# Factors of the second attention spread and applied by GpSimd per four tiles, expert up-projections issued three ahead, routing counts by matmuls, split parts stored once

### What is the reference?

```python
x = L0_attn_x                                              # [2, 1024, 128], float32
x = x + ln(attention0(ln(x)))    # 16 heads of 64, causal softmax
x = x + ln(experts(ln(x)))       # 8 experts, top 2, capacity 1.25, 128 -> 256 -> gelu -> 128
x = x + ln(attention1(ln(x)))    # 16 heads of 8, rotary, causal; scores that are exactly 0 are masked too
x = x + ln(ternary_ffn(ln(x)))   # 128 -> 512 -> relu^2 -> 128

# attention1, per head
scores = where(scores * mask == 0, -inf, scores * mask)
attn = softmax(scores); out = attn @ v

# experts: rank of a token among those sent to the same expert
rank = arange(A) - starts[se]; keep = rank < cap
```

### What does the change do?

Second attention: the sums of four tiles (16 steps) are inverted together; GpSimd spreads them, TensorE transposes them in a round of their own ("F") in one of the three pT banks, ScalarE copies them out, and GpSimd multiplies four tiles of the output at once. VectorE only copies the values out of PSUM. Experts: hT has four buffers and up-projections go three experts ahead; those of experts 0 and 1 stand between the transposes and the logits of the norm stage, and those of expert 2 before the counts. The running count of earlier tiles is no longer made by 15 dependent VectorE additions; 15 more matmuls add it up. Split parts: queries are stored once (3 stores, not 9) and loaded three times, keys are stored in five places; the stores are issued after experts E+3 and E+4 (positions E+5, E+6 of the loop), not at the last one.

```diff
+AHEAD = 3
+CHUNK = 4
+FACTORS_AT = 21
-STORED = 16 * (PARTS * PARTS + PARTS)
+STORED = 16 * (PARTS + 2 * PARTS - 1)
@@ plan of the second attention
+                for q in range(self.chunks):
+                    if step == CHUNK * heads * q + FACTORS_AT:
+                        self.add(step, "F", q, ["act"])
@@ tiles
-        hT = at(0, "hT", [P, 2, FC0, S])
+        hT = at(0, "hT", [P, AHEAD + 1, FC0, S])
-        den = sb("den", [P, 4, HPG])
-        rden = sb("rden", [P, 2, HPG])
+        den = sb("den", [P, 2, CHUNK, HPG])
+        rden = sb("rden", [P, 2, CHUNK, HPG])
-        split_q = nc.dram_tensor("split_q", (HEADS, PARTS, PARTS, DH1, T), BF16, kind="Internal").ap()
-        split_k = nc.dram_tensor("split_k", (HEADS, PARTS, DH1, T), BF16, kind="Internal").ap()
+        split_q = nc.dram_tensor("split_q", (HEADS, PARTS, DH1, T), BF16, kind="Internal").ap()
+        split_k = nc.dram_tensor("split_k", (HEADS, 2 * PARTS - 1, DH1, T), BF16, kind="Internal").ap()
@@ SyncE
+            for m in range(2, AHEAD + 2):
+                next_up(m)
             for m in range(2, B * E):
-                if m == B * E - 1:
-                    store(0, (0,))
-                    store(1, (0,))
...
+                if m + AHEAD < B * E:
+                    next_up(m + AHEAD)
                 sp.wait_ge(down_done, (m - 1) * (S // BANK))
...
+                if m == E + 5:
+                    store(0, range(PARTS))
+                if m == E + 6:
+                    store(1, range(PARTS))
@@ GpSimd
+            def spread_sums(q):
+                pool.wait_ge(sums_inverted, q + 1)
...
+                pool.tensor_copy(
+                    spread1[q % 2].rearrange("p t (h w) -> p t h w", h=HPG),
+                    rden[:, q % 2, :, :].rearrange("p t (h o) -> p t h o", o=1).to_broadcast([P, CHUNK, HPG, P // HPG]))\
+                    .then_inc(sums_spread, 1)
+            def normalise(q):
...
+                values = attn1T[:, b, c, first * P:(first + CHUNK) * P]
+                pool.wait_ge(A[1]["cp_act"], plan.side_copied("F", q))
+                pool.wait_ge(A[1]["n"], CHUNK * (q + 1))
+                pool.tensor_tensor(values, values, factor1[q % 2], ALU.mult).then_inc(normed, 1)
@@ ScalarE
-                act.wait_ge(a["o"], g + 1)
-                nc.scalar.copy(rs[:, g % 2, :], pO[:, P:2 * P]).then_inc(a["rs"], 1)
+                        if what == "F":
+                            if args >= 2:
+                                act.wait_ge(normed, args - 1)
+                            nc.scalar.copy(factor1[args % 2], pT[r % TBANKS][:, :]).then_inc(a["cp_act"], 1)
@@ VectorE
-                        dve.wait_ge(a["rs"], g + 1)
-                        nc.vector.tensor_tensor(put(*plan.order[g]), pO[:, 0:P], rs[:, g % 2, :], ALU.mult).then_inc(a["n"], 1)
+                    nc.vector.tensor_copy(put(*plan.order[g]), pO[:, 0:P]).then_inc(a["n"], 1)
-                    nc.vector.reciprocal(rden[:, g % 2, 0:plan.heads], den[:, g % 4, 0:plan.heads]).then_inc(a["rd1"], 1)
+                    nc.vector.reciprocal(rden[:, q % 2, :, :], den[:, q % 2, :, :]).then_inc(sums_inverted, 1)
-            nc.vector.memset(before[:, 0, :], 0.0).then_inc(r_, 1)
-            for n in range(1, NT):
-                dve.wait_ge(r_, 7 + n)
-                nc.vector.tensor_tensor(before[:, n, :], before[:, n - 1, :], sel0[:, n - 1, :], ALU.add).then_inc(r_, 1)
@@ TensorE
-                    pe.wait_ge(a["rd"], g + 1)
-                    nc.tensor.transpose(pO[:, P:2 * P], rdb[:, g % 2, :], ident)
+                            elif what == "F":
+                                pe.wait_ge(sums_spread, args + 1)
+                                for t in range(CHUNK):
+                                    m = nc.tensor.transpose(pT[r % TBANKS][:, t * P:(t + 1) * P], spread1[args % 2][:, t, :], ident)
+            tokens(2)
+            for u in range(3):
+                pe.wait_ge(yn_ready[1], u + 1)
+                up_unit(0, u)
+            logits(2)
+            pe.wait_ge(yn_ready[1], NB)
+            up_unit(0, 3)
+            up_unit(1, 0)
+            up_unit(1, 1)
+            tokens(3)
+            up_unit(1, 2)
+            up_unit(1, 3)
+            logits(3)
...
+            up(2)
+            pe.wait_ge(r_, 8)
             nc.tensor.matmul(bank[5][:, 0:NT * E], upperb[:, :], selb[:, :, :], start=True, stop=False, skip_group_check=True)
-            nc.tensor.matmul(bank[5][:, 0:NT * E], onesb[:, :], beforeb[:, :, :], start=False, stop=True).then_inc(rank_done, 1)
+            for n in range(1, NT):
+                m = nc.tensor.matmul(bank[5][:, n * E:NT * E], onesb[:, :], selb[:, 0:NT - n, :],
+                                     start=False, stop=(n == NT - 1), skip_group_check=True)
+            m.then_inc(rank_done, 1)
...
-                if m + 1 < B * E:
-                    up(m + 1)
+                if m + AHEAD < B * E:
+                    up(m + AHEAD)
```

More of the change, by code:

```diff
@@ L112, in __init__ @@
         self.at_step = [[] for _ in range(self.n + 8)]
+        self.chunks = 0 if project else len(self.order) // CHUNK
         self.copied = {"act": 0, "dve": 0}
@@ L148, in side, with chunk @@
         return next(r for r, (w, a, _) in enumerate(self.rounds) if (w, a) == (what, args))
+    def chunk(self, q):
+        c, b, _ = self.order[CHUNK * q]
+        first = min(qt for _, _, qt in self.order[CHUNK * q:CHUNK * (q + 1)])
+        return c, b, first
     def side_copied(self, what, args):
@@ L221, in build @@
         yn = at(136, "yn", [P, 2, TPB, D])
-        hT = at(0, "hT", [P, 2, FC0, S])
+        hT = at(0, "hT", [P, AHEAD + 1, FC0, S])
         acc = at(32, "acc", [P, NT, D])
         wgT = at(40, "wgT", [E, T])
-        router = at(48, "router", [P, 8, NT, E])
-        lg, ex, top, before, wgt, sel0, sel1, keep = (router[:, n, :, :] for n in range(8))
+        router = at(48, "router", [P, 7, NT, E])
+        lg, ex, top, wgt, sel0, sel1, keep = (router[:, n, :, :] for n in range(7))
         idx = at(52, "idx", [P, NT, 8], U32)
         selb = at(53, "selb", [P, NT, E], BF16)
-        beforeb = at(54, "beforeb", [P, NT, E], BF16)
         attn1T = at(0, "attn1T", [P, B, G1, S])
         V1 = at(32, "V1", [P, NT, P])
-        Zb = at(40, "Zb", [P, NMASK, S], BF16)
+        Zb = [at(40 + 2 * n, f"Zb{n}", [P, S], BF16) for n in range(NMASK)]
         Sm = at(46, "Sm", [P, NMASK, S])
@@ L302, in build @@
         rsb0 = wq_t[:, :, :].rearrange("p t f -> p (t f)")
-        split_q = nc.dram_tensor("split_q", (HEADS, PARTS, PARTS, DH1, T), BF16, kind="Internal").ap()
-        split_k = nc.dram_tensor("split_k", (HEADS, PARTS, DH1, T), BF16, kind="Internal").ap()
+        spread1 = [wo0s[:, CHUNK * s:CHUNK * (s + 1), :] for s in range(2)]
+        factor1 = [w1s[:, :, :].rearrange("p s f -> p (s f)"), w2s[:, :, :, :].rearrange("p s c d -> p (s c d)")]
+        split_q = nc.dram_tensor("split_q", (HEADS, PARTS, DH1, T), BF16, kind="Internal").ap()
+        split_k = nc.dram_tensor("split_k", (HEADS, 2 * PARTS - 1, DH1, T), BF16, kind="Internal").ap()
         factors = nc.dram_tensor("factors", (CH0 * B, HPC, S), F32, kind="Internal").ap()
@@ L364, in split_step_of @@
         def split_step_of(i, j):
-            return 2 * j + i + 1 if i < 2 else 2 * i + j + 1
+            return 2 * i + j + 1
         def down_bank(m, j):
@@ L484, in store, with next_up @@
                         sp.wait_ge(part_v, split_step_of(i, 1))
[L485 removed]
+                    for to in [split_q[:, k, :, cols]] if i % 2 == 0 else [split_k[:, n, :, cols] for n in range(k, 2 * PARTS - 1, PARTS)]:
                         sp.dma_start(to, part_of(i)[:, k, :]).then_inc(part_stored, 16)
[L488 to L499 removed]
+            def next_up(m):
+                sp.wait_ge(up_done, (m - 1) * per_batch)
+                sp.dma_start(w1s[:, m % 2, :], w1[m % E, :, :]).then_inc(ld_w1[m % 2], 16)
+            for m in range(2, AHEAD + 2):
+                next_up(m)
+            for m in range(2, B * E):
+                if m + AHEAD < B * E:
+                    next_up(m + AHEAD)
+                sp.wait_ge(down_done, (m - 1) * (S // BANK))
+                sp.dma_start(w2s[:, m % 2, :, :], w2[m % E, :, :].rearrange("(c p) d -> p c d", p=P)).then_inc(ld_w2[m % 2], 16)
+                if m == E + 5:
+                    store(0, range(PARTS))
+                if m == E + 6:
+                    store(1, range(PARTS))
             def stacks(half):
@@ L506, in stacks @@
                 heads, cols = slice(g * HPG, (g + 1) * HPG), slice(b * S, (b + 1) * S)
[L507 to L512, removed]
+                q_rows = split_q[heads, :, :, cols].rearrange("h i d s -> (i d) h s")
+                for r in range(PARTS):
+                    rows = slice(r * PARTS * DH1, (r + 1) * PARTS * DH1)
+                    k_rows = split_k[heads, r:r + PARTS, :, cols].rearrange("h j d s -> (j d) h s")
```

(136 more changed lines are left out.)

47 lines of the change are left out of this document (21 added, 26 removed).

### What did one profiled run look like?

The page is one execution under the profiler, slowest core; times in us unless marked ns, Lnnn a source line. Parts: engine busy times, 40 slices in busy tenths (PEclk is TensorE's granted clock), DMA queues, the critical chain, the costliest instruction groups (busy, mean ns, idle before and its releaser), DMA issues.

```text
span 1206.8 us, 27934 instructions
## 1 busy us (share of the span) xinstructions
PE 1097.1 (91%) x10106; PEld 833.2 (69%) x10106; DVE 850.5 (70%) x2462; ACT 810.4 (67%) x1911; POOL 384.0 (32%) x373
## 2 busy tenths in 40 slices
PE   5999999999999999999799996898888888888866
PEld 3787878887878888789577664666566556556635
DVE  6655656565656565665533646999999999999964
ACT  3666676666666676660333453899889989989943
POOL 1984655646454555513100214262000000000033
PEclk8999999999999999999799996999999999999989
DMA  6222222223223232200101135041210202200001
GB/s 165 60 71 64 68 63 69 54 64 85 61 71 78 71 79 71 71 19 20 42 27 35 36 109 96 2 119 33 45 40 7 45 3 45 39 8 6 2 6 36
DMA packets 35322, 62.88 MB, mean 52 GB/s; under 512 B 4810, under 2 KB 18146, under 8 KB 35186
## 3 DMA queue, kind: packets, MB, share of 16 engines
q1 hardware_dynamic: 35186, 61.09, 20.6%
HBM read 27.39 MB, written 7.47 MB: 29 GB/s over the span
## 4 chain that ended last, share of the span: by engine, by line
PE 58%; DVE 17%; issue 11%; ACT 6%; POOL 5%; DMA 2%; SPq 1%; ACTq 0%; POOLq 0%; DVEq 0%
PE pT L1325 13%; PE pO L1248 12%; PE pS L1286 11%; DVE Zb L1009 9%; PE pS L1392 5%; DVE Sm L1024 3%; PE pT L1196 3%; PE pT L1405 3%; ACT probs L787 3%; PE pS L1360 2%; PE pT L1200 2%; ACT PT L767 1%; PE pS L1491 1%; DVE stats L876 1%; POOL Kl L606 1%
## 5 line engine op out<-in xcount | busy, mean ns | idle before, releaser
L1325 PE MATMUL pT<-cst,probs 128*128 128x128 f32 x2304 | 366.4, 285 | 50.2 <-ACT probs L787 47.5
L1325 PEld LDWEIGHTS pT<-cst,probs 128*128 128x128 f32 x2304 | 255.3, 142 | 143.8 <-ACT probs L787 97.1
L787 ACT ACTIVATE probs<-probs,nmax 128x128 f32<-128x128 f32 (+7 forms) x256 | 198.6, 776 | 130.3 <-DVE nmax L1019 129.2
L767 ACT COPY PT<-pT 128x512 f32<-128x512 f32 (+3 forms) x576 | 263.4, 481 | 15.1 <-PE pT L1325 13.9
L1019 DVE CUSTOM_DVE_ANT_0 probs<-pS,causal_wide 128x128 f32<-128x128 f32 (+7 forms) x256 | 192.0, 750 | 91.0 <-PE pS L1286 83.4
L1248 PE MATMUL pO<-PT,V 128*64 128x128 f32 (+1 forms) x4608 | 231.3, 278 | 1.9 <-DVE attnT L978 1.1
L787 ACT ACTIVATE probs<-Sm,nmax 128x128 f32<-128x128 f32 (+7 forms) x256 | 199.5, 779 | 45.6 <-DVE nmax L1024 40.1
L1248 PEld LDWEIGHTS pO<-PT,V 128*64 128x64 f32 (+1 forms) x4608 | 180.3, 114 | 34.6 <-issue 19.6
L1009 DVE TENSOR_SCALAR Zb<-pS 128x128 bf16<-128x128 f32 (+7 forms) x256 | 192.8, 753 | 14.8 <-PE pS L1292 14.6
L1024 DVE CUSTOM_DVE_ANT_0 Sm<-pS,Zb 128x128 f32<-128x128 f32 (+7 forms) x256 | 193.3, 755 | 4.5
L563 POOL TENSOR_TENSOR rstd<-rstd,power 128x4 f32<-128x4 f32 x32 | 32.7, 1021 | 498.6 <-DVE rstd L883 498.6
(11 more groups left out here) (196 smaller groups left out, 1356.0 us busy)
## 6 DMA issues: line engine op xcount, KB each, us to landing
wq_t<-factors SPq DMA_DIRECT2D x32, 256.0 KB, 4.0
Qs<-Ql SPq DMA_DIRECT2D x30, 256.0 KB, 3.8
Kh<-Kh SPq DMA_DIRECT2D x30, 256.0 KB, 3.6
Kl<-Kl SPq DMA_DIRECT2D x30, 256.0 KB, 4.6
split_q<-parts SPq DMA_DIRECT2D x18, 256.0 KB, 3.2
KS<-split_k SPq DMA_DIRECT2D x24, 192.0 KB
QS<-split_q SPq DMA_DIRECT2D x8, 512.0 KB
w1s<-in_w SPq DMA_DIRECT2D x16, 128.0 KB, 2.3
```

Of the source, the lines that this page charges most:

```text
L767: nc.scalar.copy(PT[:, g % 2, h, k0 * P:(k0 + nk) * P], pT[r % TBANKS][:, 0:nk * P])\
L787: nc.scalar.activation(probs[:, i % NPROB, 0:n], src[:, 0:n], ACT.Exp, bias=nmax[:, i % 4:i % 4 + 1], scale=-1.0, accum_out=total).then_in ...
L1325: m = nc.tensor.transpose(pT[r % TBANKS][:, kt * P:(kt + 1) * P], probs[:, item % NPROB, (k0 + kt) * P:(k0 + kt + 1) * P], ident)
```

### What were the times without the change?

| what | us |
|---|---|
| time before, median of 3 (lowest, highest) | 1210.88 (1208.23, 1211.14) |
| profiled execution: its own time | 1208.57 |
| profiled execution: span | 1206.8 |
| busy over the span: TensorE, VectorE, ScalarE, GpSimd | 1097.1, 850.5, 810.4, 384.0 |
| second attention, first score matmul at | 737.59 |
| eight matmuls of one expert's up-projections, from 588.40 / 606.95 / 615.80 (chain of waits) | 6.03 / 5.28 / 3.44 |
| granted TensorE clock, 570 to 600 / 600 to 630 / 630 to 660 (share of full speed) | 0.77 / 0.89 / 1.00 |
| GpSimd: multiply 64x512 / 128x1024 float32 (lines 606, 626), mean | 1.277 / 2.389 |

### Did it help?

Run time went down by 1.3%.

The median fell from 1209.56 to 1193.39 us (four runs each). The ratio is 0.9871 with a 95% interval of 0.9835 to 0.9906, so 11 to 20 us were gained. The time lies inside the forecast range of 1168 to 1196, but the gain of 16 us is little more than half of the 29 us that were forecast.

The account below looks back on a forecast made before the run. VectorE was taken to set the second attention's pace, TensorE to bound the experts once routing is done. Gains of 17 + 13 + 0.5 less 1.5 made 29 us, from 1210.9 to 1182 us, range 1168 to 1196.

Parts of the forecast that it names:

- The wait for the stacks hardly shrinks: Between experts and second attention: stores, landing and reload still outlast the experts' end, so the 6.60 us wait gains 0.5 us.
- Two experts' up-projections leave the queue: Expert stage: up-projections of 5.28 and 3.44 us fill earlier TensorE waits; with shorter routing chain and gelu wait, 13 us gained.
- 2.3 us wait for gelu: Expert stage: the lead of the up-projections was to cover this wait, as part of the 13 us.
- VectorE loses 0.42 us per group: Second attention: spread, most of the inversion and a cheaper copy save 27 us over 64 groups, 17 us of it counted.
- ScalarE did not come level: Second attention: with VectorE near 90 of 100 us, ScalarE was to tie with it, each waiting more often.
- The last scaling lies open: Before the output projection: the last scaling by GpSimd is not hidden and costs 1.5 us.
- TensorE may stand at the new rounds: Second attention, "F" rounds: TensorE waits for GpSimd's spread, 16 stalls of 2.6 us, ending near 1223 us; slower given 0.03.

### Why was the prediction right in direction and range, and wrong in its terms?

The main cause of the 16 us is the part that I priced at half a microsecond. With the split parts stored and reloaded as before, and all the rest as changed, the kernel took 1202.8 us instead of 1193.4: the stores bring 8 to 9 us (9.4 by these medians, 7.6 by the ratios to the kernel before, 8.7 at the first score of the second attention). With the second attention's part alone (sums inverted per four tiles, spread and scaled by GpSimd) put into the kernel before it took 1204.6 us instead of 1209.5: about 5 us. That leaves some 2 us for up-projections ahead and counts by matmuls, which is within the spread of these medians. The new stores alone in the kernel before were not run, so what they bring without the rest is not shown. That the time fell into the range is in part luck: the terms of 17 and 13 us were far too large, and the stores and the last layer made up for part of that.

- *The wait for the stacks hardly shrinks (0.5 us counted).* This step failed, though the wait itself only went from 6.60 to 4.87 us. I let the end of stores and reload move with the end of TensorE's queue. But the second attention starts when the chain of stores, reload request and reload ends, and in every trace that is 3.3 to 6.8 us after TensorE is done with the experts. Eight stores in place of twelve, three of them issued early, free SyncE's queue at 718.8 us instead of 723.6. The request goes out at 722.21 instead of 726.49, and the reload takes 9.1 instead of 11.1 us. Together that is 6.3 us. Number, place and layout of the stores were not taken apart. TensorE still enters this chain at loads of weights that wait for a down-projection: in the changed kernel one stands ahead of the stores of the keys, and with these stores ahead of it the first score came only 1.1 us earlier and the kernel took as long (1193.7 us), since the request then stood behind the next such load. In the changed queue the old stores would cost more than before, for the last expert's weights wait behind them: 6.72 us of idle TensorE, first score at 740.0.
- *Two experts' up-projections leave the queue, 13 us with the shorter routing chain.* The work did move and TensorE was done with the experts 4.5 us earlier, but the term fails as a gain. With up-projections two ahead the kernel took 1192.4 us, no more than with three. With them three ahead and the counts by matmuls, but the stores as before, the first score came no earlier (740.0 us) than with the second attention's part alone (738.9). Of the sizes, three were off. The routing chain without its additions does not end sooner (first down-projection at 612.6 us, before at 612.1): TensorE, at half clock for much of the time from 592 us on, reaches the counts only at 600.33, when the selection has been ready since 595.1. With expert 2's up-projections behind the counts, these came at 593.5 us, and the first down-projection still at 612.2, as the clock was lower for longer (0.52 instead of 0.79 from 590 to 610 us). The 2.3 us wait for gelu stayed (2.32 us): ScalarE's splitting casts still stand ahead of the gelu in its order. And the last expert's weights came 1.07 us late.
- *VectorE loses 0.42 us per group, 27 us in all, of which 17 count.* VectorE does set the pace, but the term was mis-sized. I added durations where only the distance from start to start counts. The inversion lay in the gap between a masking and the maximum that depends on it: put back, it left 7.56 us per group of 768 keys, as without it. The spread cost 0.13 to 0.14 us: put back, it brought 7.69, the old value. The copy is no cheaper than the multiplication (281 against 280 ns). So the price was 0.14 us per group, at most 9 us over 64 groups, of which 5.6 arrived between first and last masking. The difference lies in single groups: four of 384 keys, for example, take 4.97 us instead of 4.77, and several others gain 0.03 us; the cause was not tested. ScalarE did not come level; it stayed at 92 of 100 us.
- *The last scaling lies open (1.5 us).* As forecast up to that point: from the last masking to the second half of the output projection it is 9.59 us instead of 7.91. It did not reach the end: that whole stretch is 2.1 us shorter than before. In the last layer the first two matmuls of an up-projection took 1.12 us, where they took 2.08 before at a granted clock of 0.50. Why the clock was high there is not settled: with the second attention's part alone the stretch took 60.0 us, as before, and 57.9 in every trace that had the early up-projections too. So 2.1 us of the measured gain come from no term of the sum; they more than made up for the open scaling, and nothing in the forecast had foreseen them.
- *TensorE may stand at the new rounds.* It did not: among the waits of that stretch there is none of TensorE for GpSimd, whose spread takes 0.61 us.

On VectorE the Trainium skill, "VectorE: DVE Perf Modes", section "The DRAIN you can't avoid", says that the next operation does not start until the pipe has emptied, but that one which is not held starts earlier. The trace agrees: the inversion, which does not need the masked tile, starts 0.08 us before the 0.82 us masking ends, and the maximum, which waits for that tile, 0.04 us after its end.

### What carries over to other kernels?

Price a removed instruction by the change in start-to-start distance, read from the timeline with and without it in that place: one that sits between two dependent instructions may be free. Before crediting work that leaves an engine's queue, follow the other chain that ends at the same point, here stores, request and reload, and ask which of them is later; two terms of a sum that meet at one point do not add. In a queue with a fixed order count what stands behind a bulk of stores too, loads of the next weights included.

### What was not expected of the hardware?

TensorE can be busy without a break and still be granted half of its clock. In the changed kernel it was busy for 4.00 of 4.00 us from 592 to 596 at 0.50 of 2.4 GHz, that is at 1.2; the 12 us before it held transposes, logits of 8 columns and matmuls with 1 and 16 rows beside the up-projections, and one idle gap of 0.54 us near 590 us. The windows of that kernel (stretch, length, busy us and instructions per engine, then clock, DMA share, GB/s):

```profile
584.00:588.00 4.00, 4.00 (x17) 2.04 (x15) 0.00 (x0) 3.30 (x6) 0.00 (x0) 1.00 0.18 55
588.00:592.00 4.00, 3.46 (x22) 2.40 (x21) 2.29 (x26) 2.91 (x5) 0.00 (x0) 0.94 0.77 272
592.00:596.00 4.00, 4.00 (x12) 2.88 (x12) 3.76 (x34) 0.32 (x1) 0.00 (x0) 0.50 0.02 4
```

An expert's up-projections, 3.44 us at full clock, took 4.84 us there in the chain of waits. So filling the idle time of the norm stage did not keep the next stretch fast. The Trainium skill, "TensorE: Matmul & The Clock Gate", section "What's actually happening", gives 1.2 and 2.4 GHz as the two levels, and the trace agrees (0.50 and 1.00 in these rows).

GpSimd's work did not visibly slow VectorE: with 7.59 us of it in 100, a masking of 640 keys still takes 0.82 us, as before.
